# Expert networks with features on partitions, 512 tokens a unit, and moments taken where rows are made

### What does this kernel compute?

```python
# decoder, four layers; one more rmsnorm behind the last
h = rmsnorm(x, n1[l]);  x = x + self_attention(h)
h2 = rmsnorm(x, n2[l]); x = x + cross_attention(h2, memory)
h3 = rmsnorm(x, n3[l]); x = x + jax.nn.silu(h3 @ Wg[l].T) * (h3 @ Wu[l].T) @ Wd[l].T
...
# expert stage: shared network on all 2048 tokens, 8 experts on 512 picked tokens
x1 = jnp.einsum('btd,hd->bth', x, sw1) + sb1
x2 = jnp.einsum('btd,hd->bth', x, sw2) + sb2
sh = _ln(jax.nn.silu(x1) * x2, s_ln_g, s_ln_b)
shared_out = jnp.einsum('bth,dh->btd', sh, sw3) + sb3
x_moe = x[index_b, index_t]
...
h1 = jnp.einsum('md,ehd->meh', x_moe, ew1) + eb1
h2 = jnp.einsum('md,ehd->meh', x_moe, ew2) + eb2
z = _ln(jax.nn.silu(h1) * h2, sel_ln_g, sel_ln_b)
out_all = jnp.einsum('meh,edh->med', z, ew3) + eb3
expert_out = jnp.take_along_axis(out_all, top1_idx[:, None, None], axis=1)[:, 0]
expert_moe_out = expert_out * expert_w[:, None]
final_out = shared_out.at[index_b, index_t].set(shared_moe_out + expert_moe_out)
```

### What was edited?

A unit of the expert networks is now one network on 512 tokens: 13 units. Features stand on the partitions. The first matmuls give gate and up rows as 128 x 512; biases ride in the activation and in the gating operation. A matmul with a centring matrix takes the mean away, four matmuls with one column each take the mean squares, and the normalising scale is applied behind the second matmul, where VectorE adds the product to the rows. All units run in one software pipeline in one phase; the two phases that transposed the rows are gone, and the expert stage's normalisation transposes them.

The moments of 14 normalisations move to the phases that make their rows: the decoder's attentions and feed-forward, the self and the cross attention. One phase in front of the decoder's loop takes the first. The addition behind the self attention moves into the attention.

```diff
             spread([("y", g // 4 - 1, i) for i in range(TB // 2)], 8, 14)
+            spread([("moment", g // 4 - 1, i) for i in range(TB)], 14, n)
...
-    plan += [("y", G // 4 - 1, i) for i in range(TB // 2)]
+    plan += [("moments", m) for m in range(G // 4 - 1)]
+    for i in range(TB // 2):
+        plan += [("y", G // 4 - 1, i)] + [("moment", G // 4 - 1, 2 * (i - 1) + t) for t in range(2) if i]
+    plan += [("moment", G // 4 - 1, TB - 2 + t) for t in range(2)] + [("moments", G // 4 - 1)]
...
+                    if add_to:
+                        consumed(dve, job)
+                        total = add_to(job[1], 2 * job[2])
+                        dve.tensor_tensor(total, total, rows, ALU.add).then_inc(s["added"], 1)
...
+                elif what == "moment":
+                    b, i = job[1:]
+                    if add_to:
+                        dve.wait_ge(s["added"], (b * TB + i) // 2 + 1)
+                    else:
+                        consumed(dve, ("y", b, i // 2))
+                    rows = (add_to or out_rows)(b, i - i % 2)
+                    moments.start(dve, b * TB + i, rows[:, i % 2, :])
+                elif what == "moments":
+                    for i in range(TB):
+                        moments.finish(dve, job[1] * TB + i)
...
+        if done >= 6:
+            plan.append(("moment", done - 6))
+            measured = done - 5
+    rest = [("moment", i) for i in range(measured, TT)]
+    return plan + [("y", 2 * quads - 2)] + rest[0:-2] + [("y", 2 * quads - 1)] + rest[-2:]
...
+                    consumed(dve, ("y", i // 2))
+                    moments.start(dve, i, out_rows(i // TB, i % TB - i % 2)[:, i % 2, :])
+                    if i:
+                        moments.finish(dve, i - 1)
+                    if i == TT - 1:
+                        moments.finish(dve, i)
...
+class Moments:
+    def __init__(self, T, made):
+        self.T, self.made, self.order = T, made, []
+    def start(self, dve, i, rows):
+        dve.bn_stats(self.T.bn[:, i, :], rows).then_inc(self.made, 1)
+        self.order.append(i)
+    def finish(self, dve, i):
+        dve.wait_ge(self.made, self.order.index(i) + 1)
+        dve.bn_aggr(self.T.mv[:, i, :], self.T.bn[:, i, :])
...
-                for i in tiles:
-                    dve.bn_stats(T.bn[:, i, :], rows(i)).then_inc(s["stats"], 1)
-                for i in tiles:
-                    dve.wait_ge(s["stats"], i + 1)
-                    dve.bn_aggr(T.mv[:, i, :], T.bn[:, i, :]).then_inc(s["stats_all"], 1)
-                dve.wait_ge(s["stats_all"], (part + 1) * half)
+                if not measured:
+                    for i in tiles:
+                        dve.bn_stats(T.bn[:, i, :], rows(i)).then_inc(s["stats"], 1)
+                    for i in tiles:
+                        dve.wait_ge(s["stats"], i + 1)
+                        dve.bn_aggr(T.mv[:, i, :], T.bn[:, i, :]).then_inc(s["stats_all"], 1)
+                    dve.wait_ge(s["stats_all"], (part + 1) * half)
...
+                    moments.start(dve, k, rows(k))
+                    if k:
+                        moments.finish(dve, k - 1)
+            moments.finish(dve, B * NH * 4 - 1)
...
+        with phase(nc, "first_moments", "moments") as (block, s):
+            moments = Moments(T, s["moments"])
+            @block.vector
+            def _(dve):
+                for i in range(TT):
+                    moments.start(dve, i, T.Y[:, i, :])
+                for i in range(TT):
+                    moments.finish(dve, i)
...
-            normalise(nc, "norm1", T, K, tile, TT, T.hT, 1e-6, False, (norms[:, 0, :], None))
+            normalise(nc, "norm1", T, K, tile, TT, T.hT, 1e-6, False, (norms[:, 0, :], None), measured=True)
             wide_attention(nc, "self", T, K, True, tokens, w_self, True, 0.25, two_rows, later)
-            normalise(nc, "norm2", T, K, tile, TT, T.hT, 1e-6, False, (norms[:, 1, :], None))
+            normalise(nc, "norm2", T, K, tile, TT, T.hT, 1e-6, False, (norms[:, 1, :], None), measured=True)
             short_attention(nc, "cross", T, K, tokens, lambda b: ctxT[:, b, :, :], w_cross, 0.25, two_rows, last)
-            normalise(nc, "norm3", T, K, tile, TT, T.hT, 1e-6, False, (norms[:, 2, :], None), loads=units)
+            normalise(nc, "norm3", T, K, tile, TT, T.hT, 1e-6, False, (norms[:, 2, :], None), loads=units, measured=True)
...
-        if not cross:
-            with phase(nc, "s1_add", "added") as (block, s):
-                @block.vector
-                def _(dve):
-                    for i in range(TT):
-                        dve.tensor_tensor(T.X[:, i, :], T.X[:, i, :], T.Y[:, i, :], ALU.add)
...
+def expert_plan(units):
+    plan = [("bias",), ("rows",), ("turn",)]
+    for u in range(units + 2):
+        if u < units:
+            plan.append(("h", u))
+        if u == 1:
+            plan += [("first", half) for half in range(2)]
+        if 0 <= u - 1 < units:
+            plan.append(("centre", u - 1))
+        if u >= 2:
+            plan.append(("out", u - 2))
+    return plan
...
+    gate_ps, up_ps, centre_ps, power_ps = T.four[:, 0:2, :], T.four[:, 2, :], T.four[:, 3, :], T.heads_ps
...
+                elif what == "h":
+                    u = job[1]
+                    k, x = units[u][0:2]
+                    if u >= 2:
+                        pe.wait_ge(s["silu"], u - 1)
                     for c in range(C):
+                        ins = pe.matmul(gate_ps[:, u % 2, :], w["w12"][:, c, k, 0:H1], x[:, c, :], start=c == 0, stop=c == C - 1)
+                    ins.then_inc(s["gate_full"], 1)
+                    if u:
+                        pe.wait_ge(s["gated"], u)
+                    for c in range(C):
+                        ins = pe.matmul(up_ps, w["w12"][:, c, k, H1:2 * H1], x[:, c, :], start=c == 0, stop=c == C - 1)
+                    ins.then_inc(s["up_full"], 1)
+                elif what == "centre":
+                    u = job[1]
+                    pe.wait_ge(s["gated"], u + 1)
+                    if u:
+                        pe.wait_ge(s["squared"], u)
+                        pe.wait_ge(s["copied"], u)
+                    pe.matmul(centre_ps, T.centring, T.gated[:, u % 2, :], start=True, stop=True).then_inc(s["centred"], 1)
+                elif what == "out":
+                    u = job[1]
+                    pe.wait_ge(s["squared"], u + 1)
+                    if u:
+                        pe.wait_ge(s["floor"], u)
+                    for n in range(MT):
+                        col = MT * (u % 2) + n
+                        ins = pe.matmul(power_ps[:, col:col + 1], T.squares[:, u % 2, n * P:(n + 1) * P], T.share, start=True,
+                                        stop=True)
+                    ins.then_inc(s["power_full"], 1)
+                    pe.wait_ge(s["copied"], u + 1)
+                    for half in range(2):
+                        part = job + (half,)
+                        take(pe, part)
+                        for t in range(2):
+                            n = 2 * half + t
+                            ins = pe.matmul(bank(part)[:, t * D:(t + 1) * D], T.centred[:, u % 2, n * P:(n + 1) * P],
+                                            w["w3"][:, units[u][0], :], start=True, stop=True)
+                        give(ins, part)
...
+                if job[0] == "h":
+                    u = job[1]
+                    k = units[u][0]
+                    act.wait_ge(s["gate_full"], u + 1)
+                    if u >= 2:
+                        act.wait_ge(s["gated"], u - 1)
+                    act.activation(T.unit_silu[:, u % 2, :], gate_ps[:, u % 2, :], ACT.Silu,
+                                   bias=w["b12"][:, 2 * k:2 * k + 1]).then_inc(s["silu"], 1)
+                elif job[0] == "centre":
+                    u = job[1]
+                    gamma = w["norms"][:, 0:1] if units[u][0] == E1 else w["norms"][:, 2:3]
+                    act.wait_ge(s["centred"], u + 1)
+                    if u >= 2:
+                        act.wait_ge(s["power_full"], u - 1)
+                    act.activation(T.squares[:, u % 2, :], centre_ps, ACT.Square).then_inc(s["squared"], 1)
+                    if u >= 2:
+                        arrived(act, ("out", u - 2, 1))
+                    act.activation(T.centred[:, u % 2, :], centre_ps, ACT.Copy, scale=gamma).then_inc(s["copied"], 1)
...
+            for u in range(len(units)):
+                pool.wait_ge(s["floor"], u + 1)
+                pool.tensor_tensor(T.unit_rstd[:, u % 2, :], T.unit_power[:, u % 2, :], K.minus_half[:, 0:MT],
                                    ALU.pow).then_inc(s["rstd"], 1)
...
+                    dve.scalar_tensor_tensor(T.gated[:, u % 2, :], up_ps, w["b12"][:, 2 * k + 1:2 * k + 2],
+                                             T.unit_silu[:, u % 2, :], ALU.add, ALU.mult).then_inc(s["gated"], 1)
+                elif what == "out":
+                    u = job[1]
```

(148 more changed lines are left out.)

123 lines of the change are left out of this document (29 added, 94 removed).

### Where does the old version spend its time?

One profiled execution on the slowest core, in us unless ns is written; L12 is line 12 of the kernel. 1 busy time (PEld: TensorE's weight loads), 2 busy tenths in 40 slices (PEclk: granted clock), 3 DMA queues, 4 the chain that ended last, 5 costly groups with the idle time before them and its releaser, 6 DMA issues. The chain is left out here.

```text
span 4866.8 us, 51727 instructions
## 1 busy us (share of the span) xinstructions
PE 3894.4 (80%) x18610; PEld 1848.1 (38%) x18612; DVE 2472.4 (51%) x5074; ACT 1536.7 (32%) x2233; POOL 774.8 (16%) x624
## 2 busy tenths in 40 slices
PE   4489879689888869888868988939784889786888
PEld 3233345324345513344523334524552122243444
DVE  5567551366652267753157654136545677562224
ACT  1155431135532125542125543101111465531110
POOL 0242020233020133111042202010002011020000
PEclk8699989779989969999969989969897699986556
DMA  1434100223200034300034300010003122101000
GB/s 38 81 46 55 23 21 12 37 44 55 29 9 32 16 49 61 40 9 32 1 57 60 47 11 32 1 54 0 0 0 45 18 31 31 26 1 43 0 0 18
DMA packets 73613, 141.86 MB, mean 29 GB/s; under 512 B 19845, under 2 KB 26054, under 8 KB 70854
## 3 DMA queue, kind: packets, MB, share of 16 engines
q1 hardware_dynamic: 67142, 129.57, 16.0%
q10 hardware_dynamic: 6210, 8.92, 0.5%
HBM read 43.72 MB, written 4.19 MB: 10 GB/s over the span
## 5 line engine op out<-in xcount | busy, mean ns | idle before, releaser
L855 ACT ACTIVATE dec_probs<-scores 128x1024 f32<-128x1024 f32 (+3 forms) x768 | 608.4, 810 | 586.3 <-PE scores L790 354.4
L902 DVE TENSOR_REDUCE dec_maxima<-ring 128x1 f32<-128x512 f32 (+3 forms) x1280 | 601.8, 523 | 210.5 <-PE ring L758 206.6
L787 PE MATMUL scores<-dec_stack_q,dec_stack_k 97*128 97x512 bf16 (+3 forms) x1536 | 432.6, 351 | 65.8 <-DMA dec_stack_q<-dec_shift_rows 57.1
L902 DVE TENSOR_REDUCE s_maxima<-ring 128x1 f32<-128x512 f32 x512 | 325.6, 683 | 106.7 <-PE ring L758 105.5
L758 PE MATMUL ring<-dec_hi 16*128 16x128 bf16 (+3 forms) x2304 | 258.9, 294 | 131.2 <-DVE dec_maxima L902 100.6
L1273 POOL TENSOR_TENSOR rstd<-mean_square,powers 128x8 f32<-128x8 f32 (+1 forms) x42 | 69.2, 1648 | 1780.6 <-DVE mean_square L1255 1406.5
L806 PE MATMUL heads_ps<-dec_probs,dec_values 128*17 128x512 f32 (+3 forms) x3072 | 345.3, 523 | 0.2
L855 ACT ACTIVATE s_probs<-scores 128x1024 f32<-128x1024 f32 x256 | 252.2, 1022 | 181.9 <-PE scores L787 173.8
L787 PEld LDWEIGHTS scores<-dec_stack_q,dec_stack_k 97*128 97x128 bf16 x1536 | 133.2, 100 | 437.3 <-issue 211.8
L1395 DVE TENSOR_TENSOR dec_probs<-scores,main_rows 128x512 f32<-128x512 f32 x128 | 88.4, 691 | 386.4 <-PE scores L1364 386.4
L895 DVE TENSOR_REDUCE dec_maxima<-ring 128x4 f32<-128x512 f32 x256 | 164.6, 685 | 162.3 <-PE ring L758 161.8
(11 more groups left out here) (427 smaller groups left out, 6131.6 us busy)
## 6 DMA issues: line engine op xcount, KB each, us to landing
dec_stack_q<-dec_parts SPq DMA_DIRECT2D x192, 128.0 KB, 6.5
dec_stack_k<-dec_parts SPq DMA_DIRECT2D x192, 128.0 KB, 7.0
main_rows<-main_rows SPq DMA_DIRECT2D x128, 128.0 KB, 2.3
dec_hi<-dec_parts SPq DMA_DIRECT2D x224, 32.0 KB, 5.9
s_stack_q<-s_parts SPq DMA_DIRECT2D x48, 128.0 KB, 6.5
s_stack_k<-s_parts SPq DMA_DIRECT2D x48, 128.0 KB, 7.0
dec_parts<-in_w_down SPq DMA_DIRECT2D x4, 1024.0 KB, 4.8
dec_stack_q<-in_w_gate SPq DMA_DIRECT2D x4, 1024.0 KB, 4.8
```

The costliest lines, as they stand in the source:

```text
L787: ins = pe.matmul(T.scores[:, unit % 2, u, c0:HALF], T.stack_k[0:ROWS, g % 2, j, i * P:(i + 1) * P], T.stack_q[0:ROWS, g % 2, j, h * HALF ...
L855: act.activation(T.probs[:, n % 2, 2 * a:2 * a + 2, c0:HALF], T.scores[:, unit % 2, :, c0:HALF], ACT.Exp, scale=scale).then_inc(s["exp_don ...
L902: ins = dve.tensor_reduce(T.maxima[:, source, i, j:j + 1], bank(job + (u,))[:, at:at + cols], AX.X, ALU.max, negate=True)
```

### What were the times without the change?

| what | value |
|---|---|
| median of 3 runs | 4864.94 us (4864.83 to 4893.57) |
| the profiled execution, its own time | 4868.73 us |
| its span in the trace | 4866.8 us, 51727 instructions |
| TensorE busy | 3894.4 us, 80% of the span |
| VectorE busy | 2472.4 us, 51% |
| ScalarE busy | 1536.7 us, 32% |
| GpSimd busy | 774.8 us, 16% |
| mean granted TensorE clock | 0.859 of full speed |

### What was expected?

The prediction took TensorE to bound the expert stage. At the high clock the networks save 210 us (about 217 less 7 for transposes) and the moments about 45 to 50, giving 4610 us, between 4545 and 4700.

### Faster or slower?

Faster: a run takes 5.5% less time than it did.

The changed kernel takes 4609.67 us (median of 4 runs, 4582.13 to 4618.38) against 4869.35 us (4864.83 to 4893.57) measured beside it: a ratio of 0.9449, 95% interval 0.9421 to 0.9478, or 260 us less. The profiled execution is the fastest of the four, 4582.13 us with a span of 4580.4 us, so its trace shows some 28 us more of a gain than the median.

What follows compares the result with a forecast made beforehand.

Steps and rivals of the forecast that it cites:

- TensorE sets the time of the stage: Expert stage before the change: TensorE is busy 294.7 of 337.5 us, most of it at a granted clock of 0.50 to 0.58.
- the high clock, because matmuls become long, full and without stops: New expert units: high clock likelier than half, 120 us against 217 for 13 units with filling, bias tables and drain.
- The price of a unit, 8.1 us: One new expert unit on TensorE: 8.1 us at the high clock, about 15.5 at half.
- Filling, bias tables and drain: Expert stage outside the 13 units: some 15 us.
- The transposes that the stage's normalisation took over: Expert stage's normalisation: holding the transposes costs 7 us, leaving 210 of the about 217 us saved.
- The moments, 45 to 50 us: Normalisations: 13 give back some 4.8 us each, 62 us, less last moments, plus some 5 us for the moved addition.
- the 1 to 1.5 us that I allowed: Each normalisation: the last moments behind the last rows take 1 to 1.5 us off the some 4.8 us given back.
- The addition that moved: Addition moved into the self attention: gives some 5 us.
- The way to the other side, units that wait through their whole chain: Expert units wait through their chain, some 330 us for 13; moments set VectorE's pace in attentions: about 4910 us; slower 0.01.

### Why was the prediction right, and where two errors met?

**The main cause, as measured.** The kernel became 260 us faster (4869.35 to 4609.67), and the new expert networks alone give 228 us of it (213 to 237). Their stage shrank from 337.5 us to 103.0. The largest part is the end of the alternation between one-row bias matmuls and 128-row ones, which had held TensorE at its lower clock, 1.2 GHz, for most of the stage. With the one-row matmuls of the old networks replaced by 128-row ones, and every wait and every other matmul kept, the stage took 193.1 us at a mean clock of 0.87. That is 144 of the 234 us. Some 39 of these 144 are not the clock: at the high clock an old unit takes 1.69 and 1.25 us in its two layers, and 1.30 and about 0.9 with tall matmuls, and there are 52 units. About 105 us are the clock. Wider matmuls, fewer of them, and shorter waits give some 46 us more (the new units run one after the other took 136.4 us behind bias tables of 10.5), and the pipeline the last 44. The split holds for this order of the steps.

**The forecast that TensorE sets the time of the stage: right.** It is busy 92.5 of the 94.0 us of the new units.

**The forecast of the high clock, because matmuls become long, full and without stops: right in its outcome, incomplete in its reason.** The clock is 1.00. But the waits between batches were not what kept the old stage at 0.50: with 128-row matmuls throughout the clock fell at each wait of 5.1 us and came back within a few matmuls, and with each wait filled by ten 128-row matmuls it still fell in the middle of an unbroken run of alternating ones. That filling shortened the stage to 292.4 us at a clock of 0.69, because the fillers brought the high clock back for a time. What I had not seen is the one-row matmuls. Eight of them a unit put into the new pipeline, each ahead of a 128-row one, took the clock to 0.53 and the kernel to 4832.61 us; the same eight in groups of four left it at 1.00 and 4662.33 us. What it is in the alternation that matters, one row for itself or the short stops that the change costs (below) and that the busy time does not show, is not settled.

The Trainium skill, "TensorE: Matmul & The Clock Gate", section "HAM oscillation — how this bites in real kernels", says that a wait between bursts of matmuls throttles the clock and the next burst starts cold, and advises restructuring the loop. The fall behind each 5.09 us wait, in the run with 128-row matmuls throughout, agrees. The Trainium skill, on the same page, section "What's actually happening", says that "activity releases the throttle"; here the trace limits that, since 25 us of matmuls without a wait, a batch of the old first layer with every third one of one row, did not release it.

**The price of a unit, 8.1 us: too high.** It took 6.91. I had divided a group's busy time by its records (0.47 us for 512 columns, 0.16 for a short one). The first group holds the slow first matmuls of the gathering, and the short ones had nine columns where the new have one; from start to start they take 0.43 and 0.10. Filling, bias tables and drain took 103.0 - 13 x 6.91 = 13.2 us, forecast 15. The transposes that the stage's normalisation took over cost 3.1 us, not 7: with the new networks alone, it takes 12.2 us from its first power to the next phase where it took 9.1, because they run beside the scaling. So the stage's own trace gives 337.5 - 103.0 - 3.1 = 231 us, and the kernel with the new networks alone 228, where 210 were forecast.

**The moments, 45 to 50 us: too high for the kernel as a whole.** (The terms of that sum, 62 less 13 to 20 and plus 5, give 48 to 54.) Alone the moments gave 27 us (19 to 39), and some 32 to 37 on top of the new networks. At the normalisations themselves the forecast holds. From the last addition to the first transpose they give back 2.8 us behind the self attention, 3.6 behind the cross attention and 3.6 to 4.1 behind the feed-forward network, where 3.3 to 3.8 were forecast. Only behind the self attention is the tail longer than the 1 to 1.5 us that I allowed: the time from the last addition to the normalisation's first instruction rose from 0.7 to 2.5 us. The addition that moved gives 5.5 us, forecast 5 (from the attention's last addition to the next transpose it took 22.6 us and takes 14.2, 3.0 of the difference being the moments).

The rest of the gap lies outside these normalisations. The phase added in front of the decoder costs some 3.5 us: the first power of the decoder's layers comes 31.4 us behind the power before it, where it came 27.9 us behind. And the four layers became only some 21 us shorter, in the mean of four traces without the moved moments and five with them, although the normalisations in them give back some 40. Whether the phases that now take the moments became slower by the rest, or swings of the attention hide it (the five traces lie up to 45 us apart), is not shown.

Two errors nearly cancelled: the networks gave 228 us and not 210, and the moments the remaining 32 of the 260 us and not the 45 that the sum used. That is why the sum, 4610, met 4609.67. The closeness is luck and says little of the terms.

**The way to the other side, units that wait through their whole chain: false.** Even run strictly one after the other, the 13 units take 136 us and not 330. Its other half, moments that set the pace of the attentions on VectorE and make the kernel slower, did not come either: the moments alone made the kernel 27 us faster.

### What carries over to other kernels?

Look in the timeline at what TensorE issues where the granted clock stays at half although the engine is busy: a bias as a one-row matmul behind every tall one (or every two) cost this stage far more than its own time, and it can ride in an activation or in a gating operation on another engine. Take the price of a matmul from start to start in a dense timeline, not from the busy time of a group. Where work moves from a phase into the one before it, measure the whole stretch and not only the phase that became shorter: here some 40 us at the normalisations were some 21 us of the layers.

### What did the runs show of the hardware that was not expected?

- Alternating one-row and 128-row matmuls brought the granted clock from 1.00 to half while TensorE was busy in 27.9 of 27.9 us, and held it at a mean of 0.53 for the next 263 us; four one-row matmuls in a row, as many in all, left it at 1.00.
- Put into the waits of the old networks, each of the five blocks of ten 128-row matmuls that began at the low clock ended at the high one; among the alternating matmuls behind them it fell again in five of the seven batches.
- A change of height costs time of its own: at the high clock alternating matmuls of 256 columns start every 0.63 us, 128-row ones alone every 0.43 and four one-row ones in a row every 0.48.
- The same attention, with equal counts of instructions on TensorE and VectorE, took 422.6 us at a mean clock of 0.90 and 448.1 at 0.82 in two programs that are equal up to there. What sets its clock was not tried.
